# The last two blocks of a graph layer as one written-out sequence

### What does this kernel compute?

```python
def _gat(x, src, dst, W, a_src, a_dst, b, concat):
    h = (x @ W).reshape(n, h_, c_)
    e = (h * a_src).sum(-1)[src] + (h * a_dst).sum(-1)[dst]
    e = jnp.where(e > 0, e, 0.2 * e)
    m = jax.ops.segment_max(e, dst, num_segments=n)
    w = jnp.exp(e - m[dst])
    denom = jax.ops.segment_sum(w, dst, num_segments=n)
    alpha = w / (denom[dst] + 1e-16)
    out = jax.ops.segment_sum(h[src] * alpha[:, :, None], dst, num_segments=n)
    out = out.reshape(n, h_ * c_) if concat else out.mean(axis=1)
    return out + b
...
h = elu(_gat(x, W1, concat) + x @ s1W + s1b)     # 128 -> 4 heads x 64
h = elu(_gat(h, W2, concat) + h @ s2W + s2b)     # 256 -> 4 heads x 64
h = elu(_gat(h, W3, mean) + h @ s3W + s3b)       # 256 -> 6 heads x 128, mean
return _layernorm(x + h)
```

### What does the change do?

One sequence per engine replaces the pair loops of the last two blocks of a layer (R, S, T are the last three blocks). The last block has PSUM banks and a row buffer of its own, its window spread, expansion and score stand in the loop of block R, and registers with the bases are loaded at other places. The last row store writes 128 rows; the last output store and residual load go in parts of 48 and 5 rows. In the preparation each late fifth of x has its own signal, two fifths change queues, one store moves to ScalarE's queue, and the indices are made earlier.

```diff
+def node_parts(i):
+
+    n = nodes(i)
+    return ((0, n),) if n % 16 == 0 else ((0, n - n % 16), (n - n % 16, n))
...
-    feats = [dram(f"feats{l.number}", (N, l.ROW)) for l in DENSE]
+    feats = [dram(f"feats{l.number}", (NP if l.number else N, l.ROW)) for l in DENSE]
...
+    def row_buffer(B):
+
+        return rowt if B % BLKS == BLKS - 1 else rowb[B % 2]
+
+    def heads_bank(B):
+
+        return ps[3] if B % BLKS == BLKS - 1 else ps[5]
+
+    def expansion_bank(B):
+
+        return ps[5] if B % BLKS == BLKS - 1 else ps[4]
+
+    def row_bank(B):
+
+        return ps[4] if B % BLKS == BLKS - 1 else ps[6]
...
-                      ).then_inc(sem("x_in0" if c < 2 else "x_in1"), 16)
+                      ).then_inc(sem("x_in0" if c < 2 else f"x_in{c}"), 16)
...
-        load_fifth(sp, 1)
+        load_fifth(sp, 0)
...
-            if c >= NCH - 2:
-                rest = slice(0, (NCH - 1) * CB) if c == NCH - 2 else own
+            if c == NCH - 2:
+                rest = slice(0, (NCH - 1) * CB)
...
-                sp.dma_start(feats[l.number + 1][i * NODES:i * NODES + nodes(i), :], rowb[B % 2][0:nodes(i), 0:nxt.ROW]).then_inc(lsem(f"row_stored{B % 2}"), 16)
+                sp.dma_start(feats[l.number + 1][i * NODES:(i + 1) * NODES, :], row_buffer(B)[:, 0:nxt.ROW]).then_inc(lsem(f"row_stored{B % 2}"), 16)
...
-                sp.dma_start(out[i * NODES:i * NODES + nodes(i), :], yb[i % 2][0:nodes(i), :]).then_inc(lsem(f"out{i % 2}"), 16)
+                for r0, r1 in node_parts(i):
+                    sp.dma_start(out[i * NODES + r0:i * NODES + r1, :], yb[i % 2][r0:r1, :]).then_inc(lsem(f"out{i % 2}"), 16)
...
-        load_fifth(act, 0)
...
+        load_fifth(act, 1)
...
+        act.wait_ge(sem("x_scored"), NCH)
+        act.wait_ge(sem("X_copied"), NCH)
+        own = slice((NCH - 1) * CB, BLKS)
+        act.dma_start(feats[0].rearrange("(p k) c -> p k c", k=BLKS)[XT0:XP, own, :], X[XT0:XP, own, :]).then_inc(sem("feats0_out"), 16)
...
+        def layer_end(S, bases):
+
+            R, T = S - 1, S + 1
+            for p in range(pairs(BLKS - 2)):
+                if p == 5:
+                    exponential(T)
+                evacuate(S, p, bases)
+            elu(R)
+            last = load_bases(T)
+            for p in range(pairs(BLKS - 1)):
+                evacuate(T, p, last)
+            keep_turned(R)
+            deviation(R)
+            keep_scores(R)
+            elu(S)
+            elu(T)
+            keep_turned(S)
+            keep_scores(S)
+            deviation(S)
+            keep_turned(T)
+            keep_scores(T)
+            deviation(T)
...
             if k < 2:
                 pe.wait_ge(sem("x_in0"), 48)
-            else:
-                pe.wait_ge(sem("x_in1"), 48)
+            elif k in (2, 3, 5):
+                pe.wait_ge(sem(f"x_in{min(k, NCH - 1)}"), 16)
...
-            if B:
+            sums, z = sums_of(l, B), heads_bank(B)
+            if B and i < BLKS - 1:
...
+        def layer_end(S):
+
+            R, T = S - 1, S + 1
+            for p in range(5):
+                aggregate(S, p)
+            heads(R)
+            aggregate(S, 5)
+            aggregate(S, 6)
+            turn_weights(T)
+            for p in range(7, pairs(BLKS - 2)):
+                aggregate(S, p)
+            for p in range(pairs(BLKS - 1)):
+                aggregate(T, p)
+            turn_row(R)
+            heads(S)
+            score_row(R)
+            heads(T)
+            turn_row(S)
+            score_row(S)
+            turn_row(T)
+            score_row(T)
...
+            ending = i == BLKS - 3
             for p in range(pairs(i)):
                 if p == 0 and i == 0:
                     spread_windows(B + 1)
                 aggregate(B, p)
-                if p == 8 and i < BLKS - 2:
+                if p == (3 if ending else 8):
                     spread_windows(B + 2)
                     pe.wait_ge(lsem("d_windows"), B + 3)
-                if more:
-                    if p == 1 - shift // 2:
-                        expand(B + 1)
-                    elif p == 3 - shift:
-                        turn_scores(B + 1)
-                    elif p == (4 if shift else 7):
-                        turn_weights(B + 1)
-                if prior:
-                    if p == (2 if not shift else 5):
+                if p == 1:
+                    expand(B + 1)
+                elif p == 3:
+                    turn_scores(B + 1)
+                elif p == 7:
+                    turn_weights(B + 1)
+                elif p == 6 and ending:
+                    expand(B + 2)
+                elif p == 9 and ending:
+                    turn_scores(B + 2)
...
+        v.wait_ge(sem("pe_prep"), pe_count("src_turned"))
+        v.tensor_copy(idx, ps[1][:, 0:ETILES]).then_inc(sem("dve_made"), 1)
...
+        def layer_end(S, bases, last):
+
+            R, T = S - 1, S + 1
+            segment_max(T)
+            add_column(S, 1, bases)
+            add_column(S, 2, bases)
+            normalize(R - 1)
+            alphas(T)
+            add_column(S, 3, bases)
+            weight_windows(T, 0)
+            add_column(S, 4, bases)
+            for g in range(1, groups(BLKS - 1)):
+                weight_windows(T, g)
+            add_column(S, 5, bases)
+            add_column(S, 6, bases)
+            combine(R)
+            for p in range(7, pairs(BLKS - 2)):
+                add_column(S, p, bases)
+            activate(R)
+            for p in range(1, pairs(BLKS - 1)):
+                add_column(T, p, last)
+            normalize(R)
+            combine(S)
+            activate(S)
+            combine(T)
+            normalize(S)
+            activate(T)
+            normalize(T)
+            for later in range(T + 1, T + 3):
+                if later < TOTAL:
+                    for part in range(3):
+                        build_windows(v, later, part)
...
+                elif p == 3:
+                    following = load_bases(B + 1)
+                    if ending:
+                        last = load_bases(B + 2)
+                    score(B + 1)
+                elif p == 4:
+                    segment_max(B + 1)
+                    if ending:
+                        spread_blocks(B + 2)
+                elif p == 5:
+                    alphas(B + 1)
+                elif p == 7:
+                    weight_windows(B + 1, 0)
+                elif p == 8:
+                    for g in range(1, groups(i + 1)):
+                        weight_windows(B + 1, g)
+                elif p == 9 and ending:
+                    score(B + 2)
```

More of the change, by code:

```diff
@@ L1599, in load_residual @@
                     sp.wait_ge(lsem("residual_added"), i - 1)
-                sp.dma_start(x0[i % 2][0:nodes(i), :], x[i * NODES:i * NODES + nodes(i), :]).then_inc(lsem(f"residual{i % 2}"), 16)
+                for r0, r1 in node_parts(i):
+                    sp.dma_start(x0[i % 2][r0:r1, :], x[i * NODES + r0:i * NODES + r1, :]).then_inc(lsem(f"residual{i % 2}"), 16)
         sp.wait_ge(sem("prep_rows_out"), 32)
@@ L1767, in deviation, with load_bases @@
                 nc.scalar.activation(rstd[i % 2][0:n, 1:2], rstd[i % 2][0:n, 0:1], ACT.Sqrt).then_inc(lsem("deviations"), 1)
+        def load_bases(B):
+            l, i = placed(B)
+            return nc.values_load_multi_w_load_instructions(
+                baseI[0:1, i * PAIRS_B:i * PAIRS_B + pairs(i)], engines=[act.engine], min_val=0, max_val=NODES,
+                skip_runtime_bounds_check_because="clamped when made")[1]
+        def layer_end(S, bases):
[19 more added lines that the diff above has]
+            deviation(T)
         act.wait_ge(sem("dve_made"), dve_count("tables_made"))
@@ L1771, in fast_act @@
             l, i = placed(B)
-            more, prior = i < BLKS - 1, i > 0
-            ahead = i == BLKS - 2
+            if i == BLKS - 1:
+                continue
             if i == 0:
                 exponential(B)
-            _, bases = nc.values_load_multi_w_load_instructions(
-                baseI[0:1, i * PAIRS_B:i * PAIRS_B + pairs(i)], engines=[act.engine], min_val=0, max_val=NODES,
-                skip_runtime_bounds_check_because="clamped when made")
+            bases = load_bases(B)
+            if i == BLKS - 2:
+                layer_end(B, bases)
+                continue
             for p in range(pairs(i)):
-                if p == (6 if ahead else 3) and prior and more:
+                if p == 3 and i:
                     elu(B - 1)
-                if p == (3 if ahead else 5) and more:
+                if p == 5:
                     exponential(B + 1)
                 evacuate(B, p, bases)
-                if p == (7 if ahead else 5) and prior and more:
+                if p == 5 and i:
                     keep_turned(B - 1)
-                if p == (9 if ahead else 8) and prior and more:
+                if p == 8 and i:
                     keep_scores(B - 1)
```

(106 more changed lines are left out.)

49 lines of the change are left out of this document (24 added, 25 removed).

### What does the profiler show before the change?

How to read it: one execution, slowest core, us unless ns; L and a number is a source line. 1 busy time by engine, 2 the same in 40 slices (tenths; PEclk the granted TensorE clock), 3 DMA queues, 4 the chain that set the end, 5 groups by cost and what they waited for, 6 DMA issues and landing times.

```text
span 1751.9 us, 26650 instructions
## 1 busy us (share of the span) xinstructions
PE 1244.9 (71%) x8446; PEld 1198.3 (68%) x8446; DVE 915.0 (52%) x2593; ACT 380.6 (22%) x1124; POOL 1219.9 (70%) x1271
## 2 busy tenths in 40 slices
PE   7367667666666627777788787863777777778777
PEld 7356666656666527777777777752777777777776
DVE  5555555445555325555555554532666666666664
ACT  2011111111111101222122122110233333333334
POOL 3777777777777177777777777617777777777770
PEclk9986666666666658888888888875888888888888
DMA  5423333333333144444444444414444444444440
GB/s 155 140 69 76 77 76 77 75 76 76 76 77 75 50 113 120 129 128 128 129 130 129 127 130 130 118 45 117 130 133 132 131 132 133 132 133 132 131 120 7
DMA packets 114749, 188.15 MB, mean 107 GB/s; under 512 B 24533, under 2 KB 79651, under 8 KB 114576
## 3 DMA queue, kind: packets, MB, share of 16 engines
q0 software_dynamic: 53504, 139.42, 31.3%
q1 hardware_dynamic: 60282, 45.69, 8.7%
q10 hardware_dynamic: 816, 1.25, 0.3%
HBM read 175.33 MB, written 10.93 MB: 106 GB/s over the span
## 4 chain that ended last, share of the span: by engine, by line
PE 36%; POOL 25%; DVE 14%; DMA 12%; issue 10%; ACT 2%; DVEq 1%; SPq 0%; POOLq 0%; ACTq 0%
POOL mem L1643 25%; PE ps L1916 22%; DMA mem<-feats,mem 11%; PE ps L1879 3%; DVE mem L2190 2%; PE ps L1959 2%; PE ps L1938 2%; PE ps L1896 2%; DVE mem L2183 2%; DVE mem L2185 1%; PE ps L1888 1%; DVE mem L2172 1%; DVE mem L2154 1%; DVE mem L2170 1%; DVE mem L2158 1%
## 5 line engine op out<-in xcount | busy, mean ns | idle before, releaser
L1643 POOL DMA_INDIRECT mem<-feats,mem x1248 | 1212.4, 971 | 485.6 <-issue 327.8
L1916 PE MATMUL ps<-mem 128*128 128x128 f32 x4900 | 806.8, 328 | 2.0 <-DVE mem L2212 0.6
L1916 PEld LDWEIGHTS ps<-mem 128*128 128x128 f32 x4900 | 746.3, 238 | 5.4 <-issue 1.0
L1738 ACT ACTIVATE mem<-ps 128x160 f32 (+4 forms) x735 | 226.1, 308 | 997.6 <-PE ps L1916 976.9
L1896 PE MATMUL ps<-mem 128*80 128x48 f32 (+2 forms) x150 | 38.1, 350 | 404.1 <-DVE mem L2161 404.1
L1896 PEld LDWEIGHTS ps<-mem 128*80 128x80 f32 (+2 forms) x150 | 26.4, 233 | 419.1 <-DVE mem L2161 419.1
L2154 DVE TENSOR_TENSOR mem<-mem,ps 128x80 f32<-128x80 f32 (+6 forms) x99 | 20.4, 226 | 340.4 <-DMA mem<-feats,mem 333.6
L2202 DVE TENSOR_TENSOR mem<-mem,ps 128x420 f32<-128x420 f32 (+1 forms) x294 | 181.2, 660 | 8.3 <-PE ps L1905 7.4
L2212 DVE TENSOR_TENSOR mem<-mem,ps 128x4 f32 (+2 forms) x660 | 110.4, 167 | 115.4 <-ACT mem L1738 81.7
L1938 PEld LDWEIGHTS ps<-mem 128*128 128x128 f32 (+1 forms) x1200 | 152.2, 200 | 4.0
L1938 PE MATMUL ps<-mem 128*128 128x64 f32 (+3 forms) x1200 | 151.1, 282 | 0.0
(11 more groups left out here) (146 smaller groups left out, 987.0 us busy)
## 6 DMA issues: line engine op xcount, KB each, us to landing
mem<-feats,mem POOLq DMA_INDIRECT x1248
mem<-dloc_d SPq DMA_DIRECT2D x300, 52.5 KB
mem<-mask_d SPq DMA_DIRECT2D x48, 140.6 KB
mem<-mask_d SPq DMA_DIRECT2D x24, 210.9 KB
feats<-mem SPq DMA_DIRECT2D x24, 131.0 KB
feats<-mem SPq DMA_DIRECT2D x24, 130.0 KB
mem<-in_x SPq DMA_DIRECT2D x24, 64.0 KB
out<-mem SPq DMA_DIRECT2D x24, 64.0 KB
```

The source lines that it names most:

```text
L1643: pool.indirect_dma_start(out=rows_of(l, B, t, t + 1)[:, 0, :], out_offset=None, in_=feats[l.number], in_offset=bass.IndirectOffsetOnAxis( ...
L1738: nc.scalar.activation(o.rearrange("p (d h) w -> p d h w", h=l.H), i_, ACT.Copy).then_inc(lsem("evacuated"), 1)
L1916: last = nc.tensor.matmul(z[:, d * ZW:(d + 1) * ZW], lhsT=rows_of(l, B, 2 * p + k, 2 * p + k + 1)[:, 0, d * P:(d + 1) * P], rhs=wide_weigh ...
```

### How long did it take before?

| | us |
|---|---|
| median of 3 runs | 1752.99 (1752.6 to 1756.36) |
| the profiled execution | 1753.78, span 1751.9 |
| TensorE matmul busy | 1244.9 (71%) |
| GpSimd busy | 1219.9 (70%) |
| VectorE busy | 915.0 (52%) |
| ScalarE busy | 380.6 (22%) |
| mean granted clock of TensorE | 0.806 of full speed |

### Did it help?

Change in run time: -1.3%.

The kernel takes 1734.11 us (median; 1726.41 to 1734.84) against 1754.67 us before: a ratio of 0.987, 95% interval 0.9844 to 0.9896. Three of the four runs lie within 1.1 us of each other; the one of 1726.41 us was not profiled, and why it was faster stays open. The profiled execution has a span of 1731.9 us against 1751.9.

A forecast was written before the change was run, and what follows sets the result against it. Gathers on GpSimd were taken to pace the layers, with chains of small steps and waits between them. The sum was 1753 - 5 - 6 - 4 - 3 = 1735 us, range 1727 to 1744.

The forecast's parts named there:

- The early score: End of layer 0: last block's expansion and register loads a block earlier, score some 4 us sooner, 2.5 us reaching the end.
- Own banks offset the work put behind the sums: Layer ends: last block's heads run without the combination before them, merely offsetting head and row work put after its aggregation.
- The way to slower that the forecast feared: Two earlier blocks' heads, transpose, scores behind fifteen aggregations: 2.5 us more per end, wider store gains nothing; 1757.5 us; slower 0.04.
- The row store: Last row store before the next layer's gathers: 128 rows instead of 53 spread better, about 2.5 us less than 5.08.
- The ends together: Stretches without gathers after the layers: 5 us less after layer 0, 6 after layer 1, 4 at the end.
- The extra 1 us after layer 1: End of layer 1: gain of 6 us against 5 after layer 0, because its matmuls are longer.
- The preparation: Before the first gather: split signals let first columns' transposes and scores precede x's late fifths; first gather about 3 us earlier.
- The change hardly touches the gathers: Inside layers: gathers on GpSimd set the pace and stay nearly untouched; the change acts where they stand still.

### Why was the prediction right in its sum and wrong in several terms?

**The main cause.** The written-out order of the layers' ends made the kernel faster. With the old order of the ends, but the new stores and preparation, the kernel took 1746.4 us against 1734.1 changed and 1754.7 before (1756.3 beside that run); its three ends were 22.0 us longer than the changed ones. What the order does is seen by cutting an end at the turn of the last block's weights, ahead of which stands the last softmax on VectorE. TensorE now runs 56 matmul instructions ahead of it at the end of layer 0 and 71 behind, where it ran 46 and 89. After layer 1 it is the same, before and then changed:

```profile
1131.63:1146.51 14.88, 12.02 (x86) 10.95 (x84) 9.07 (x27) 3.29 (x12) 0.00 (x0) 0.89 0.16 48
1146.51:1169.68 23.17, 19.42 (x159) 17.84 (x159) 7.86 (x27) 5.86 (x22) 0.00 (x0) 0.96 0.07 22
```

```profile
1121.75:1136.73 14.98, 14.34 (x123) 13.69 (x121) 9.25 (x27) 3.92 (x15) 0.00 (x0) 1.00 0.16 48
1136.73:1152.51 15.78, 14.28 (x123) 13.16 (x123) 7.33 (x24) 5.33 (x21) 0.00 (x0) 0.99 0.09 27
```

The time up to the weights is about what it was (13.1 against 14.0 us, 15.0 against 14.9); that from the weights to the row store fell from 17.0 to 11.4 and from 23.2 to 15.8 us. What moved ahead of the weights are two sums of block S and the heads of block R, 18 matmul instructions after layer 0 and 36 after layer 1: work moved into a wait that was there anyway. The heads of S and the rows and scores of R now stand behind the last sum. From the weights to the end of the last sum it took 9.99 us before and 5.08 changed after layer 0, 15.49 and 7.53 after layer 1; from there to the row store 6.97 and 6.33, 7.64 and 8.25.

Part of the gain is time that TensorE works and not time that it waits. After layer 1, up to the store, it was busy for 31.4 us in 245 matmul instructions before and for 28.6 in 246 changed, at the granted clocks of the rows above (0.89 and 0.96 before, 1.00 and 0.99 changed); its idle time fell from 6.6 to 2.1 us. No run parts this clock from the order.

That the moved sums and heads alone do it was not tried by itself. The own banks and the early score were taken out one by one and gave under 1 us per end. The last block's expansion and window spread, which also stand a block earlier, and the new order on ScalarE and VectorE were not put back alone.

- **The early score: it did not reach the end.** The forecast gave 2.5 us of the end of layer 0 to the last block's score coming some 4 us earlier, and built the other ends likewise. It did come 3.4 us earlier after the last gather. But the exponential behind it, ready at 573.84 us, started only at 576.46, behind five evacuations (ScalarE carrying sums out of PSUM). The forecast had named these five and taken off too little for them: with the score put back late, the kernel took 1730.5 us and its end after layer 0 was 0.1 us longer, the other two shorter.
- **"Own banks offset the work put behind the sums": true, but both are small.** With the banks shared again the kernel took 1734.8 us and each end grew by 0.6 to 0.9 us. The way to slower that the forecast feared, 2.5 us an end from side work behind the sums, did not come: from the last sum to the store it took 0.6 us less after layer 0 and 0.6 more after layer 1. Of the heads only those of S and T stand behind all fifteen sums; those of R stand behind five. What the forecast left out is that sums and heads had moved ahead of the weights.
- **The row store: right.** The estimate was 2.5 us each. With 53 rows put back the two ends grew by 2.5 us each, and the kernel took 1742.1 us; the store itself took 5.04 us there after layer 0, and 1.89 with 128 rows. The Trainium skill, DMA: Bandwidth & Descriptors, "Why a DMA increments its semaphore by 16 and not by 1", says that such a transfer is spread over the largest number of engines up to 16 that divides the slowest dimension of both its sides: 16 engines for 128 rows and one for 53. The trace agrees, in the two times just given.
- **The ends together: too small by 10.8 us.** Forecast 5 + 6 + 4 = 15, measured 9.65 + 10.05 + 6.07 = 25.8. The mis-sized term is the order of the work: the store's 5.0 us came as forecast, and what the forecast put at 10 us beside it measured 20.8. The extra 1 us after layer 1 was laid to longer matmuls; in the stretches without gathers of before they are more there, 288 against 151, and not longer (39.65 us for 288 are 0.14 us each, 26.34 for 151 are 0.17).
- **The preparation: right in size, not in its working.** Forecast 3 us, measured 2.9: the first gather starts at 31.80 in place of 34.68, and at 31.8 to 32.4 in the six traces with this preparation. But the first columns' work did not fit ahead of the late fifths. TensorE's first transposes start later than before, at 9.39 us in place of 6.45, and what went is its second wait; the 9.40 us that the forecast called a wait are the transfer, of which TensorE stood idle for 6.10. Whether the signals of their own or the changed queues did this no run parts. Its starts, before and then changed:

```profile
6.45 1.90 PE L1818 MATMUL ps<-mem 125*128 125x125 f32 x8 [1.43 <-DMA mem<-in_x]
14.46 1.10 PE L1818 MATMUL ps<-mem 125*128 125x125 f32 x4 [6.10 <-DMA mem<-in_x]
```

```profile
9.39 1.90 PE L1867 MATMUL ps<-mem 125*128 125x125 f32 x8 [4.37 <-DMA mem<-in_x]
```

- **"The change hardly touches the gathers": wrong, and it hid the miss above.** The three stretches of gathers grew by 8.65 us, 6.0 of it in layer 2. There the cause is VectorE's register load, moved from a block's start to pair 3: with it back at the block's start the gathers of layer 2 took 529.8 us in place of 537.1, and the kernel 1728.4 us, which by the times alone does not part from 1734.1. With the load at pair 3 the gathers and VectorE's softmax keep one phase, in which two gathers of most blocks (20 of 24) start just behind the start of a scan and take 1.29 and 1.21 us in place of 0.95. The 2.7 us in layers 0 and 1 are not settled; those stretches vary by that much from trace to trace (533.9 to 540.0 and 526.8 to 528.7).

So the sum came out by luck (forecast 1735, measured 1734.1): 10.8 us too little at the ends met 8.65 us not counted inside the layers.

### What carries over to other kernels?

At the end of a stage, look for the last wait that another engine's chain sets, and count how much work still stands behind it; pulling work ahead of that wait paid here, and starting the chain earlier pays only if nothing else holds its next link. Try a store that the next stage waits for with more rows, even if it writes rows nobody reads: 128 in place of 53 were worth 2.5 us each here. When a register load or any step of fixed length moves inside a loop paced by gathers, look at the single gathers' durations afterwards.

### What did the hardware show that was not expected?

- A gather's time on GpSimd depends on what VectorE has just started. In layer 2 of the changed kernel, a gather that starts up to 0.3 us after the second or the third scan of the softmax has started ends 1.37 to 1.39 us after the scan's start, whenever it started itself (40 gathers of 1.10 to 1.33 us). In the kernel before and in the one with the register load at the block's start the same two scans do this, again with 1.37 to 1.39 us. Both inputs of either scan lie in SBUF. The 44 gathers that start while VectorE multiplies the weights into the windows, a step with an input in PSUM, take 0.95 us, and so do those that start just ahead of either scan. In 19 of 20 blocks the gather behind one that the second scan held starts 0.15 to 0.18 us after the start of the third, so held gathers come in pairs. The Trainium skill, SBUF — State Buffer, "SBUF: two separate sides", says that GpSimd and some VectorE operations, such as those with two inputs in SBUF, take a shared pair of ports exclusively, so that one waits for the other's whole instruction. The held gathers agree with such a wait for the scan. The other way round the trace shows less than that: the scan that started 0.27 us into a gather of 0.95 us (at 1620.04) kept its 0.62 us and did not wait for the gather's end.
- A full clock of TensorE was worth next to nothing where another engine's chain set the time. At the end of layer 0 of the kernel before, the granted clock was 0.64 of full speed ahead of the last weights, and filler matmuls, whose result nobody reads, raised it to 1.00 of 2.4 GHz there; the part shortened by 0.5 us and the kernel took 1756.1 us against 1756.3. TensorE then waited for VectorE at full clock, fell to half of it once it worked again, and did the work behind the weights at 0.78. In the changed order it did that work at 1.00, after a wait of 1.2 us in place of 2.2. Where TensorE itself is in the chain the clock does count: the five sums that hold the last block's exponential took 4.04 us (20 matmul instructions from 572.06, clock 0.59 over the stretch), and as many took 2.66 from 581.95, at 1.00.
